# A convolution and expert kernel: TensorE convolutions with two by two outputs per slot, router and gates on TensorE and GpSimd

### Which function is being tuned?

```python
h = silu(dwconv3(x_s, sw_dw) * bc(sbn1_s) + bc(sbn1_b))
out_s = silu(conv1x1(h, sw_pw) * bc(sbn2_s) + bc(sbn2_b))
g = silu(mean(x_d, axis=(2, 3)) @ rw1.T + rb1)
probs = softmax(g @ rw2.T + rb2)
gate = top 2 of 4 probs, the others 0
def expert(we, s1, b1, wd, s2, b2, wp, s3, b3):
    h = silu(conv1x1(x_d, we) * bc(s1) + bc(b1))      # 128 -> 256 channels
    h = silu(dwconv3(h, wd) * bc(s2) + bc(b2))        # depthwise 3x3
    return conv1x1(h, wp) * bc(s3) + bc(b3) + x_d     # 256 -> 128
out_d = einsum("ebchw,be->bchw", experts, gate)
out = conv1x1(concat([out_s, out_d]), pw) * bc(bn_s) + bc(bn_b) + x
```

### What was edited?

In the TensorE convolutions one slot row held four input rows of a channel and gave two output rows; three column offsets were summed, in tiles of four channel groups by two halves. Now eight slot entries per channel hold four rows by two column parities and give two rows by two columns of output; two offsets `d` are summed over 256 positions, in two rounds of four groups by two halves. `h_rows` is kept by row parity and column parity, the fill takes eight transfers instead of four, eviction and unshuffle go in four parts instead of two, and the matmuls that read the result do so with a strided view. The router's second layer is a matmul on TensorE, and most of the small operations of router and gates go from VectorE to 27 GpSimd operations per image. The lists of all engines are in a new order with new lags.

```diff
-TROWS, TGROUPS, TCH, SLOTS = 2, 4, 16, 4
+
+
+TROWS, TGROUPS, TCH, SLOTS = 2, 8, 8, 4
+TCOLS = 4
+ROUNDS = TGROUPS // TCOLS
+PARTS = TROWS * ROUNDS
 PAIRS = ROWS // 2
 IMG_PAIRS = H // 2
-PADS = 2
+CPAIRS = W // 2
+SLOT_W = CPAIRS + 1
+PLANE = (IMG_PAIRS + 1) * SLOT_W
+QUARTER = PX // 4
...
-N_CHOOSE, N_GATE = 14, 13
...
+N_DVE, N_POOL = 8, 27
+POOL_RANK, POOL_IDX, POOL_DEN, POOL_NORM, POOL_GATE_SUM = 4, 8, 9, 12, 19
...
-PE_ORDER = (("final", 0, -3), ("spw", -2), ("proj", -2), ("sconv", -1), ("expand", 0, 1), ("expand", 2, 2),
-            ("conv", -1), ("expand", 1, 1), ("router", 10), ("expand", 3, 2), ("final", 1, -2))
-ACT_ORDER = (("silu", 6), ("center", 0, -1), ("expert", 2, -2), ("expert", 1, -2), ("prod", 4, -1),
-             ("center", 1, -1), ("hidden", 9), ("prod", 5, -1), ("prod", 6, -1), ("shared_out", -2),
-             ("prod", 7, -1), ("prod", 8, -1), ("prod", 0, 0), ("shared_hidden", 1, -1), ("shared_hidden", 0, -1),
-             ("expand", 0, 1), ("prod", 1, 0), ("expand", 2, 2), ("sum", 10), ("conv", 0, -1), ("conv", 1, -1),
-             ("expand", 1, 1), ("prod", 2, 0), ("expert", 0, -1), ("expand", 3, 2), ("prod", 3, 0))
...
-POOL_ORDER = (("add", 1, 0), ("add", 2, 0), ("add", 3, 0), ("add", 4, 0), ("add", 5, 0), ("add", 6, 0),
-              ("add", 7, 0), ("add", 8, 0))
-SP_ORDER = (("fill_slots", -1), ("load_sum", 10), ("store", 1, -3), ("load_res", -2), ("load_slots", 0),
-            ("load_xd", 4), ("unshuffle_sconv", -1), ("store", 0, -3), ("fetch", 6), ("unshuffle_conv", -1))
...
+PE_ORDER = (("logit", 9), ("expand", 3, 3), ("conv", 0), ("final", 1, -1), ("expand", 1, 2), ("expand", 2, 3),
+            ("sconv", 1), ("final", 0, -1), ("expand", 0, 3), ("spw", 0), ("proj", 0), ("router", 10))
...
+ACT_ORDER = (("expand", 0, 3), ("prod", 7, 1), ("center", 1, 1), ("prod", 8, 1), ("shared_out", 0), ("prod", 0, 2),
+             ("sum", 10), ("prod", 1, 2), ("hidden", 10), ("prod", 2, 2), ("expert", 2, 1), ("silu", 10),
+             ("expand", 3, 4), ("prod", 3, 2), ("conv", 0, 1), ("conv", 1, 1), ("conv", 2, 1), ("conv", 3, 1),
+             ("prod", 4, 2), ("expert", 0, 1), ("expand", 1, 3), ("center", 0, 2), ("expand", 2, 4),
+             ("prod", 5, 2), ("shared_hidden", 0, 2), ("shared_hidden", 1, 2), ("shared_hidden", 2, 2),
+             ("shared_hidden", 3, 2), ("prod", 6, 2), ("expert", 1, 1))
...
-        x_slot = sb("x_slot", [TGROUPS, PAIRS, W])
+        x_slot = sb("x_slot", [TGROUPS, PAIRS, SLOT_W])
-        h_rows = sb("h_rows", [2 * IMG_PAIRS + 2 * PADS, W])
-        h_slot = sb("h_slot", [TGROUPS, PAIRS, W])
+        h_rows = sb("h_rows", [2, 2 * (PLANE + 1)])
+        h_slot = sb("h_slot", [TGROUPS, PAIRS, SLOT_W])
-        conv_out = sb("conv_out", [TROWS, HALF])
-        sconv_out = sb("sconv_out", [TROWS, HALF])
+        conv_out = sb("conv_out", [PARTS, QUARTER])
...
-                odd = IMG_PAIRS + PADS
-                for r, row in enumerate((odd - 1, 0, odd, 1)):
-                    row += PAIRS * c
-                    sp.dma_start(h_slot[r::SLOTS].rearrange("p g m x -> p g (m x)"),
-                                 h_rows[:, row:row + PAIRS, :].rearrange("p m x -> p (m x)")
-                                 ).then_inc(hslot_in, 16)
-
-            def unshuffle(src, dst, s):
-                for j in range(TROWS):
-                    sp.dma_start(dst[j::TROWS].rearrange("p (o m) -> p o m", o=2), src[:, j, :]).then_inc(s, 16)
+                for r in range(SLOTS):
+                    first = (PAIRS * c + r // 2) * SLOT_W
+                    for q in range(2):
+                        at = PLANE * q + first
+                        sp.dma_start(h_slot[2 * r + q::2 * SLOTS].rearrange("p g m x -> p g (m x)"),
+                                     h_rows[:, 1 - r % 2, at:at + PAIRS * SLOT_W]).then_inc(hslot_in, 16)
+            def unshuffle(src, dst, part, s):
+                sp.dma_start(dst[part::PARTS].rearrange("p (o x) -> p o x", o=4), src[:, part, :]).then_inc(s, 16)
...
+            def route(k, part, lap):
...
+                elif part in (23, 24):
+                    s = part - 23
+                    pool.wait_ge(sel_in[par], due(sel_in[par], 16 * K * (i_static // 2 + 1), lap))
+                    w = weights(par, s, X_PROJ, 256).rearrange("p (b o) -> p b o", b=2)
+                    tt(w, w, weights(par, s, X_S3, P).unsqueeze(1).broadcast_to([P, 2, P]), ALU.mult)
+                else:
+                    s = part - 25
+                    if i_static >= 2:
+                        pool.wait_ge(pe_proj, due(pe_proj, CHUNKS * (i_static - 1), lap))
+                    tt(proj_w[:, par, s, :], weights(par, s, X_PROJ, 256),
+                       gate[:, par, s:s + 1].broadcast_to([P, 256]), ALU.mult)
...
+                act.wait_ge(pe_router, due(pe_router, i_static + 1, lap))
                 if i_static >= 1:
-                    act.wait_ge(dve_choose, due(dve_choose, N_CHOOSE * (i_static - 1) + 2, lap))
-                nc.scalar.activation(hid[:], pre[:], ACT.Silu).then_inc(act_hid, 1)
+                    act.wait_ge(pe_logit, due(pe_logit, i_static, lap))
+                nc.scalar.activation(hid[0:R, :], mm[plan[("router", k)][0]][0:R, 0:1], ACT.Silu,
+                                     bias=stat[0:R, S_RB1:S_RB1 + 1], scale=1.0 / (H * W)).then_inc(act_hid, 1)
...
+                for o in range(2):
+                    place = h_rows[:, o].rearrange("p (q x) -> p q x", q=2)[:, :, 0:PLANE]
+                    place = place.rearrange("p q (m x) -> p m x q", x=SLOT_W)
+                    nc.scalar.activation(place[:, PAIRS * c + o:PAIRS * (c + 1) + o, 0:CPAIRS, :],
+                                         src.rearrange("p (m o x q) -> p o m x q", o=2, q=2, x=CPAIRS)[:, o], ACT.Silu,
+                                         bias=bias, scale=scale).then_inc(act_h[b], 1)
...
-                nc.scalar.activation(conv_out[:, j, :], mm[plan[("conv", k)][0]][:, HALF * j:HALF * (j + 1)], ACT.Silu,
+                nc.scalar.activation(conv_out[:, j, :], mm[plan[("conv", k)][0]][:, QUARTER * j:QUARTER * (j + 1)], ACT.Silu,
...
+            def compare(k, lap):
+
+                i_static = k // CHUNKS
+                done = N_DVE * i_static
+                src = mm[plan[("logit", k)][0]][:, 0:E]
+                by_f = src.unsqueeze(1).broadcast_to([P, E, E])
                 by_e = logit[:].unsqueeze(2).broadcast_to([P, E, E])
+                dve.wait_ge(pe_logit, due(pe_logit, i_static + 1, lap))
+                nc.vector.tensor_copy(logit[:], src).then_inc(dve_route, 1)
+                nc.vector.reduce_max(lmax[:], src, AX_X).then_inc(dve_route, 1)
+                dve.wait_ge(dve_route, due(dve_route, done + 1, lap))
+                if i_static >= 1:
+                    dve.wait_ge(pool_route, due(pool_route, N_POOL * i_static, lap))
+                nc.vector.tensor_tensor(equal[:], by_f, by_e, ALU.is_equal).then_inc(dve_route, 1)
+                nc.vector.tensor_tensor(above[:], by_f, by_e, ALU.is_gt).then_inc(dve_route, 1)
+                dve.wait_ge(dve_route, due(dve_route, done + 2, lap))
+                nc.vector.tensor_scalar(zed[:], src, lmax[:], -1.0, ALU.subtract, ALU.add).then_inc(dve_route, 1)
+
...
-                for t, dx in enumerate((0, -1, 1)):
-                    x0, x1 = max(0, -dx), W - max(0, dx)
-                    for g in range(TGROUPS):
-                        for j in range(TROWS):
-                            rows = slice(64 * j, 64 * (j + 1))
-                            dst = ps[32 * g:32 * (g + 1), HALF * j:HALF * (j + 1)].rearrange("p (m x) -> p m x", x=W)
-                            mmul = nc.tensor.matmul(dst[:, :, x0:x1], w[rows, 32 * (3 * g + dx + 1):32 * (3 * g + dx + 2)],
-                                                    slots[rows, g, :, x0 + dx:x1 + dx], start=(t == 0), stop=(t == 2),
-                                                    tile_position=(64 * j, 32 * g))
+                for u in range(ROUNDS):
+                    for d in range(2):
+                        for gc in range(TCOLS):
+                            for j in range(TROWS):
+                                rows, g = slice(64 * j, 64 * (j + 1)), TCOLS * u + gc
+                                at = QUARTER * (ROUNDS * j + u)
+                                mmul = nc.tensor.matmul(ps[32 * gc:32 * (gc + 1), at:at + QUARTER],
+                                                        w[rows, 32 * (2 * g + d):32 * (2 * g + d + 1)],
+                                                        slots[rows, g, :, d:d + CPAIRS], start=(d == 0), stop=(d == 1),
+                                                        tile_position=(64 * j, 32 * gc))
...
+                    dst = ps[:, HALF * n:HALF * (n + 1)].rearrange("p (m o x) -> p o m x", o=2, x=W)
+                    for o in range(2):
+                        mmul = nc.tensor.matmul(dst[:, o], stat[:, S_SPW:S_SPW + P], natural(h2s[:], n, o),
```

(140 more changed lines are left out.)

308 lines of the change are left out of this document (124 added, 184 removed).

### What did one profiled run look like?

How to read it: one execution, slowest core, us unless ns; L and a number is a source line. 1 busy time by engine, 2 the same in 40 slices (tenths; PEclk the granted TensorE clock), 3 DMA queues, 4 the chain that set the end, 5 groups by cost and what they waited for, 6 DMA issues and landing times.

```text
span 1920.2 us, 29904 instructions
## 1 busy us (share of the span) xinstructions
PE 1843.9 (96%) x9604; PEld 732.4 (38%) x9604; DVE 1707.8 (89%) x1747; ACT 1562.9 (81%) x1634; POOL 1189.6 (62%) x516
## 2 busy tenths in 40 slices
PE   4799999999999999999999999999999999999998
PEld 2233343343433433333333333333334343343333
DVE  1799989999889999899998999998999989998896
ACT  4888798888888888788887888778888887888784
POOL 0766666656756666566565666666665665666673
PEclk9899999999999999999999999999999999999999
DMA  6466566575565665655655656647557556556443
GB/s 245 150 216 210 174 239 210 172 258 177 186 229 184 229 213 178 232 196 188 239 194 189 221 189 213 227 155 241 202 179 256 174 193 219 179 187 219 162 177 144
DMA packets 133958, 386.18 MB, mean 201 GB/s; under 512 B 14864, under 2 KB 14864, under 8 KB 125584
## 3 DMA queue, kind: packets, MB, share of 16 engines
q1 hardware_dynamic: 133776, 383.97, 58.1%
HBM read 182.59 MB, written 67.11 MB: 130 GB/s over the span
## 4 chain that ended last, share of the span: by engine, by line
PE 75%; DVE 15%; issue 6%; ACT 2%; DMA 1%; DVEq 0%; SPq 0%; POOL 0%; ACTq 0%
PE mm L820 21%; PE mm L765 19%; PE mm L833 17%; PE mm L779 13%; DVE acc L698 8%; PE mm L802 4%; DVE rank_hit L659 2%; DVE x_res L720 1%; ACT h L476 1%; DVE logit_terms L595 1%; DMA x_sum<-x 1%; DVE zed L611 1%; DVE gate_all L662 1%; ACT prod L496 0%; DVE logit L602 0%
## 5 line engine op out<-in xcount | busy, mean ns | idle before, releaser
L427 POOL TENSOR_TENSOR part_sum<-part_sum,prod 128x1008 f32<-128x1008 f32 (+3 forms) x512 | 1189.4, 2323 | 701.6 <-ACT prod L496 679.1
L698 DVE SCALAR_TENSOR_TENSOR acc<-h,sel,acc 128x1008 f32<-128x1008 f32 (+3 forms) x1024 | 1258.7, 1259 | 42.8 <-ACT acc L506 23.1
L496 ACT ACTIVATE prod<-h,sel 128x1008 f32<-128x1008 f32 (+3 forms) x512 | 560.3, 1119 | 1.6 <-POOL part_sum L427 1.6
L765 PE MATMUL mm<-x_d,sel 128*128 128x512 f32 x1024 | 484.3, 613 | 16.5 <-ACT sconv_out L536 9.2
L820 PE MATMUL mm<-h,proj_w 128*128 128x512 f32 x1024 | 454.9, 597 | 8.9 <-DVE x_res L720 6.7
L765 PEld LDWEIGHTS mm<-x_d,sel 128*128 128x128 f32 x1024 | 178.0, 190 | 310.6 <-issue 219.6
L820 PEld LDWEIGHTS mm<-h,proj_w 128*128 128x128 f32 x1024 | 191.4, 190 | 264.8 <-issue 233.6
L476 ACT ACTIVATE h<-mm,sel 128x1024 f32<-128x1024 f32 x192 | 230.6, 1201 | 51.7 <-PE mm L765 51.7
L833 PE MATMUL mm<-out_s,pw_s 128*128 128x512 f32 x512 | 244.5, 600 | 8.9 <-ACT h_rows L476 8.9
L833 PE MATMUL mm<-out_d,pw_s 128*128 128x512 f32 x512 | 240.6, 592 | 0.0
L536 ACT ACTIVATE sconv_out<-mm,stat 128x512 f32<-128x512 f32 x128 | 92.6, 773 | 160.6 <-PE mm L779 160.6
(11 more groups left out here) (52 smaller groups left out, 884.7 us busy)
## 6 DMA issues: line engine op xcount, KB each, us to landing
x_slot<-xs SPq DMA_DIRECT2D x64, 1024.0 KB, 6.0
h_slot<-h_rows SPq DMA_DIRECT2D x256, 256.0 KB, 3.0
x_sum<-x SPq DMA_DIRECT2D x64, 512.0 KB, 4.4
x_d<-x SPq DMA_DIRECT2D x64, 512.0 KB, 6.9
h2s<-sconv_out SPq DMA_DIRECT2D x128, 256.0 KB, 6.5
h<-conv_out SPq DMA_DIRECT2D x128, 256.0 KB, 3.3
x_res<-x SPq DMA_DIRECT2D x64, 512.0 KB, 4.8
out<-x_d SPq DMA_DIRECT2D x64, 512.0 KB, 3.7
```

Of the source, the lines that this page charges most:

```text
L427: nc.gpsimd.tensor_tensor(total, total, prod[:, (n - 1) % PRODS, rows, x0:x1], ALU.add).then_inc(pool_add, 1)
L496: nc.scalar.activation(dst[:, r0 - ROWS * c:r1 - ROWS * c, x0:x1], h[:, POOL_BLOCK, r0 + dy:r1 + dy, x0 + dx:x1 + dx], ACT.Copy, scale=wei ...
L698: nc.vector.scalar_tensor_tensor(dst, src, w, dst, ALU.mult, ALU.add).then_inc(dve_tap[b], 1)
L765: mmul = nc.tensor.matmul(ps[:, HALF * n:HALF * (n + 1)], weights(par, b // 2, X_EXP + P * (b % 2), P), x_d[:, par, ROWS * c + ROWS // 2 * ...
```

### What were the times without the change?

| | |
|---|---|
| median of three runs | 1920.41 us (1919.61 to 1921.65) |
| profiled execution | 1922.32 us, span 1920.2 us |
| TensorE clock granted | 0.995 |
| chain that ended last | PE 75%, DVE 15%, issue 6%, ACT 2%, DMA 1% |
| transfers (share of 16 engines) | 58.1%, 133776 packets, 383.97 MB |
| ScalarE waiting for the shared convolution (L779) | 160.6 us |

### What happened to the run time?

The edit cost 0.92% of the run time.

The changed kernel took 1938.56 us (median of four runs, 1936.45 to 1941.87), 1.0092 times the kernel before (1921.03 us with a fourth run added; 95% interval 1.0074 to 1.0109). It is 0.9% slower, where 1830 us and a gain of 4.7% were forecast.

The account below looks back on a forecast made before the run. TensorE was taken as the limit, busy 1843.9 of 1920.2 us. Shorter convolutions would save 110 us, with 20 us given back for late evictions: 1830 us, range 1785 to 1885, chance of faster 0.88.

Parts of the forecast that it names:

- columns pace its convolutions: TensorE's two 3x3 convolutions per step: columns, not issue, set the rate; 2.58 to 1.72 us each, 110 us on the path.
- the 20 us set aside for late evictions: With two PSUM buffers, late evictions stall TensorE; 20 us of the 110 us gain given back.
- the list of what is added: Added ScalarE eviction work: 1.7 us a step, 111 us in all, raising ScalarE to some 1674 us; DMA transfers more numerous.
- the eviction of expansion block 3 in two halves: On ScalarE, block 3 of the expansion leaves in two halves, 0.34 us more a step.
- The convolution's pieces of 256: ScalarE evicts a convolution in four pieces of about 560 ns, 2.24 us instead of 1.55, twice a step.
- no limit here: VectorE, busy 1707.8 us before, does not limit; it loses most of its small gate and router operations.
- stay few: The router's records on TensorE stay few; no time was given for them.
- The strongest rival: ScalarE becomes the limit, slot and unshuffle transfers land late, TensorE waits; near 1945 us; slower in all given 0.09.

### Why was the prediction wrong?

The prediction was 1830 us, a gain, from convolutions with a third less work on TensorE; the changed kernel took 1938.56 us, 0.9% more than the 1921.03 us before.

**The main cause.** Two strided accesses, which the new pixel order brought, took back the whole gain of the convolutions. With both made contiguous and all else of the change kept, the kernel took 1827.82 us: they cost 111 us. The strided eviction alone accounts for 36 us (with it written in contiguous runs the kernel took 1902.39 us), the strided reads of two sets of matmuls for 74 us (with those contiguous it took 1864.54 us). With contiguous reads the pixels of two branches stay in the convolution's order, so those 74 us are a price that was measured and not a gain that is ready to take; the contiguous eviction gives the same values in the same places.

**Right: TensorE paces the kernel, and columns pace its convolutions.** The prediction took rounds of eight matmuls of 256 columns to cost half of 512. A convolution fell from 2.71 to 1.89 us, 0.82 us where 0.86 was forecast. The forecast TensorE busy time of 1734 us is nearly the 1733.3 us of the kernel without the two strided accesses. In part that is luck: the convolutions' busy time fell there by 104 us (356 to 252.3), not 110, and other groups moved by some us either way. It is luck too that this kernel's 1827.82 us lies so near the forecast of 1830: the 20 us set aside for late evictions did not show in ordinary steps, and the router's groups, held at nothing, cost 38 us of it.

**The step that failed: the list of what is added had no term for how the result is read.** The diff shows it: the pointwise matmul and the projection's block 3 read `natural(...)`, a view that takes neighbouring columns in turn from two places 1 KB apart. The prediction put this at nothing without a reason. In the changed kernel each of the two sets takes 2.17 us where 512 contiguous columns in two matmuls take 1.72 us, 0.9 us a step for both. With contiguous reads ordinary steps became 0.8 us shorter, some 52 us over all steps. The rest of the 74 us lies mostly in the 14 steps with the router, in 10 of which the granted clock fell in the changed kernel and in one with contiguous reads, and at the turns of the engines' loops. It is not that matmuls of 256 columns are too short: in a kernel in which block 3's read contiguous values in 256 columns they took 1.72 us, weight loads included. Round four places instead of two, at the same distance, the pointwise read took 3.47 us.

The Trainium skill bears on this: "Advanced Engine Details and Errata", section "SBUF Cachelines", says that SBUF has lines of 16 bytes, that two hits on a line are needed to hide its latency, and that a different line at each access is penalised. The traces agree in direction: here each access went to another line, and the eviction as well as the matmuls slowed down. How large the penalty is the page doesn't say; here it was 1.26 times for the matmul read between two places (2.17 over 1.72), 2.0 times between four, and 1.64 times for ScalarE's write between two (1272 over 776 ns). Why four places cost more than two the rule as it stands doesn't tell, since both reads change the line at each access; no run here isolates the mechanism.

**A term mis-sized: the eviction of expansion block 3 in two halves.** It was priced at 0.34 us more a step, from pieces of 512 that took 773 ns. The pieces took 1272 ns, because they alternate at each element between two places of `h_rows`; together 2.3 us instead of the 1.2 of one whole piece. The convolution that TensorE makes meanwhile needs only 1.89 us now, so it no longer covers the eviction, and TensorE waited 0.6 us in each ordinary step. With the same pieces written in contiguous runs they took 776 ns and the wait was gone, and the kernel 36 us faster; the forecast had set aside 20 us for late evictions of any kind. The convolution's pieces of 256 were priced well one by one (560 ns forecast, 571 measured). But four of them overlap to 1.93 us of busy time (123.3 us over 64), where 2.24 were counted.

**Terms left out: routing, on VectorE and on TensorE.** The prediction called VectorE "no limit here" and wrote that the router's records "stay few" on TensorE. Before, an image with routing took 3.8 us more than four of the last steps, which have none (28.1 us each). By the trace 2.0 of these us stand in two steps in which TensorE waits for VectorE's evictions, with routing operations just before them on VectorE; moving these could return them. The other 1.6 us were the router's own matmuls on TensorE, with a wait of 0.47 us behind them. That reading rests on the trace alone; no run took the routing off either engine in the old kernel. In the changed kernel the matmuls are fewer, but not cheap: two tiny groups in a rotation of two PSUM buffers leave nothing to cover the projection's eviction, and TensorE waits 1.17 us. The step with them takes 30.2 us where the clock stays up and 31.1 to 31.7 where it falls, away from the turns of the loops, instead of 28.1. Without these two groups the kernel took 1892.70 us, so they cost 46 us in this kernel. About what left VectorE's path came back on TensorE's.

**The strongest rival was half right.** It had the kernel slower because ScalarE becomes the limit and transfers land late, for 1945 us. The time was near, the mechanism was not: ScalarE's total did rise to 1683.7 us (1674 forecast). That nearness is luck, since the dear eviction of block 3 made up for the overlapping pieces: with that eviction contiguous as well as the reads, the total was 1627.4. TensorE's contiguous reads alone gave 74 us though the group of the slow eviction took as long as before (147.8 us against 148.7), and with both accesses contiguous ScalarE ran at 89% without holding TensorE up in ordinary steps. Nor did late transfers hold TensorE: its only long wait for a transfer in the changed kernel is one of 9.9 us for the experts' weights at the start.

**Still open.** The changed kernel begins later (its first pointwise matmul starts at 87.5 instead of 77.1 us). Also, at the four turns of the engines' loops the step lengths exceed their usual ones by 6 to 8 us, where before it was 2 to 4, some 18 us in all. Waits of 1.4 to 4.1 us without a releaser stand there in the traces of TensorE, VectorE and ScalarE, at different moments. No run isolated either; the new order of the lists may be behind both. Nor does any run show why the clock falls behind the router's wait in some steps and not in others of the same kernel.

### What carries over to other kernels?

When a layout change makes one stage cheaper, price every access that the new layout makes strided, on the writing and on the reading side: here two of them cost 111 us against a gain of about 105 (2 x 0.82 us in 64 steps). Often only the order of the loop over a view has to change: swapping two dimensions of the eviction gave 36 us with the same values in the same places. And a tiny matmul group is not free in a rotation of two buffers, because a group before it must be evicted with nothing to hide it: two such groups per image cost 46 us here.

### What did the runs show of the hardware?

- ScalarE's write in turn to two places cost 1272 ns for 512 elements, in runs of 32 it cost 776 ns, although the read from PSUM was then the strided one. A strided read from PSUM showed no price on ScalarE: contiguous pieces of 512 took 773 ns before.
- A matmul's moving read with neighbouring columns 1 KB apart took 1.26 times (two places) or 2.0 times (four places) the contiguous one.
- Weight loads of 190 ns hid wholly behind matmul records of 256 columns (eight records in 1.72 us). Writing every other row of 64 values in PSUM cost these matmuls nothing.
- The granted clock did not fall behind every wait of 1.1 to 1.4 us for the projection's eviction. In the changed kernel it fell to 1.2 GHz in 10 of 14 such places and stayed at 2.4 in four; with the eviction contiguous in 3 of 14, with the two sets of matmuls contiguous in one, with both in 2.
